# A decoder on eight cores: every engine's calls in new orders, and 18 dummy matmuls instead of 23

### What does this kernel compute?

```python
x = x + _L0_attn_ref(_layernorm(x), Wq, Wk, Wv, Wp)     # 16 heads, ternary weights, int8 activations
x = x + _L0_xattn_ref(_layernorm(x), ctx_512, ctx_512)  # 32 query heads, 8 key heads of 8
x = x + _L0_ffn_ref(_layernorm(x), ...)                 # 64 experts, top 8, and a shared one
x = x + _L1_attn_ref(_layernorm(x), w_project, w_out)   # causal, 16 heads
x = x + _L1_xattn_ref(_layernorm(x), ctx_512, Wq, w_kc_q, w_kc_kv, W_qr, W_kr, Wo)  # latent
x = x + _L1_ffn_ref(_layernorm(x), gate_w, up_w, down_w, ...)  # fp8-rounded weights, 768 wide
```

### What was edited?

No call computes anything else than before. The order of the calls changes on TensorE, ScalarE, GpSimd and VectorE, in nearly every phase, and so does the placing of the dummy matmuls. Early in TensorE's list they go from 8, 2, 7 and 2 to 4, 1, 6, 1, 1 and 2, all ahead of the first matmul of the attention; the pair in the fold is gone. One is added in the cross-attention and one in the last feed-forward network, and three of the four before the latent attention are taken out.

```diff
 (TensorE)
-            keep_warm(8, 6)
+            keep_warm(4, 6)
             weight_sums(0, 2, 0)
+            keep_warm(1, 6)
             context_T(0)
+            keep_warm(6, 6)
+            attention_xT(0)
+            keep_warm(1, 6)
+            weight_sums(2, 3, 1)
             context_T(1)
+            fold_g_piece(0)
+            keep_warm(1, 6)
+            attention_xT(1)
             keep_warm(2, 6)
-            weight_sums(2, 3, 1)
-            attention_xT(0)
-            keep_warm(7, 6)
-            attention_xT(1)
             attention_qk(0)
-            fold_g_piece(0)
             attention_qk(1)
+            fold_g_piece(1)
+            fold_t_piece(0)
             attention_v(0)
             attention_v(1)
-            fold_t_piece(0)
             weight_sums(3, 4, 2)
             fold_a_piece(0)
             qkT(0, 0)
-            fold_g_piece(1)
-            keep_warm(2, 6)
             fold_t_piece(1)
             qkT(1, 0)
+            fold_a_piece(1)
             fold_n_piece(0)
             scores(0, 0)
-            fold_a_piece(1)
...
             cross_probs_T(0, 1, 1)
+            keep_warm(1, 4)
             cross_attend(1, 0, 1)
...
-            expert_in(2)
             routing_in(0)
             routing_in(1)
+            expert_in(2)
+            routing_in(2)
+            expert_in(3)
+            expert_in(4)
...
             yT(1, 1)
-            keep_warm(1, 6)
             project_out(1, 1, wout_s)
-            keep_warm(2, 6)
             query_T(0, 1)
             keep_warm(1, 6)
             latent_queries(0, 0)
             latent_queries(0, 1)
+            query_T(1, 1)
             latent_scores(0, 0)
-            query_T(1, 1)
...
             moe_xT(1, 1)
+            keep_warm(1, 7)
             ffn_out(0)
...
 (ScalarE)
             begin()
+            magnitude(0)
             context_out(0)
+            magnitude(1)
+            magnitude(2)
             context_out(1)
-            magnitude(0)
-            magnitude(1)
             context_T(0)
-            magnitude(2)
             context_T(1)
...
 (VectorE)
             quantize_x(0)
+            quantize_x(1)
             thresholds(0, 2, 1)
             ternary(0)
             ternary(1)
             thresholds(2, 3, 2)
             query_scales()
-            quantize_x(1)
+            ternary(2)
+            head_scales(1)
             head_scales(0)
-            head_scales(1)
-            ternary(2)
             quantize_qk(0)
```

More of the change, by code:

```diff
@@ L726, in _ @@
             attention_probs_T(0, 0)
+            fold_g_piece(3)
             attention_probs_T(0, 1)
-            fold_g_piece(3)
+            fold_a_piece(2)
             attention_attend(0, 0)
-            fold_a_piece(2)
+            attention_attend(0, 1)
             fold_n_piece(2)
-            attention_attend(0, 1)
             attention_probs_T(1, 0)
@@ L762, in _ @@
             cross_scores(0, 1)
+            cross_scores(1, 1)
+            cross_attend(0, 0, 0)
             cross_attend(1, 0, 0)
-            cross_scores(1, 1)
             cross_attend(0, 0, 1)
@@ L770, in _ @@
             cross_attend(0, 1, 1)
+            fold_t_piece(6)
             cross_probs_T(1, 1, 0)
-            fold_t_piece(6)
             cross_probs_T(1, 1, 1)
+            fold_g_piece(7)
             cross_attend(1, 1, 0)
-            fold_g_piece(7)
             cross_attend(1, 1, 1)
+            fold_n_piece(6)
             moe_xT(0, 0)
@@ L789, in _ @@
             routing_T(1)
-            expert_in(2)
             routing_in(0)
             routing_in(1)
+            expert_in(2)
+            routing_in(2)
+            expert_in(3)
+            expert_in(4)
+            routing_in(3)
+            routing_in(4)
+            expert_out(0)
+            expert_in(5)
             latent_kvT(0)
             latent_kvT(1)
[L795 to L801, removed]
             expert_out(1)
             expert_out(2)
+            expert_in(6)
             routing_in(5)
-            expert_in(6)
             expert_in(7)
+            routing_in(6)
             expert_out(3)
-            expert_out(4)
-            routing_in(6)
             routing_in(7)
             expert_in(8)
+            routing_in(8)
+            expert_out(4)
             expert_out(5)
-            routing_in(8)
+            routing_in(9)
             expert_in(9)
+            expert_in(10)
             expert_out(6)
-            expert_in(10)
-            routing_in(9)
+            expert_out(7)
             expert_in(11)
-            expert_out(7)
             routing_in(10)
+            expert_out(8)
             routing_in(11)
-            expert_out(8)
             expert_in(12)
+            expert_in(13)
             routing_in(12)
-            expert_in(13)
             expert_out(9)
@@ L835, in _ @@
             expert_in(16)
+            routing_in(15)
+            routing_in(16)
+            expert_out(13)
+            expert_out(14)
             expert_in(17)
-            expert_out(13)
-            routing_in(16)
             routing_in(17)
             expert_in(18)
-            expert_out(14)
             expert_in(19)
@@ L845, in _ @@
             routing_in(18)
+            routing_in(19)
             expert_in(20)
-            routing_in(19)
+            expert_in(21)
             expert_out(17)
+            expert_in(22)
             routing_in(20)
             routing_in(21)
-            expert_in(21)
-            expert_in(22)
             expert_out(18)
-            expert_in(23)
             expert_out(19)
             routing_in(22)
+            expert_in(23)
+            expert_out(20)
             expert_in(24)
-            expert_out(20)
-            expert_out(21)
+            expert_in(25)
             routing_in(23)
             routing_in(24)
-            expert_in(25)
+            expert_out(21)
             expert_out(22)
-            expert_in(26)
-            expert_out(23)
             routing_in(25)
             routing_in(26)
+            expert_in(26)
             expert_in(27)
+            expert_out(23)
+            expert_out(24)
             expert_in(28)
-            expert_out(24)
+            routing_in(27)
             expert_out(25)
-            routing_in(27)
+            expert_out(26)
+            expert_in(29)
             routing_in(28)
-            expert_in(29)
-            expert_out(26)
             expert_in(30)
+            expert_out(27)
             routing_in(29)
-            expert_out(27)
+            expert_in(31)
+            routing_in(30)
             expert_out(28)
-            routing_in(30)
-            expert_in(31)
+            expert_in(32)
             routing_in(31)
-            expert_in(32)
             expert_out(29)
@@ L949, in _ @@
             ffn_in(8)
+            ffn_in(9)
             ffn_out(3)
@@ L1217, in _ @@
             attention_exp(0, 0)
+            head_values(0, 0, vbd)
+            fold_n_copy(1)
             attention_exp(0, 1)
-            fold_n_copy(1)
-            head_values(0, 0, vbd)
+            attention_exp(1, 0)
+            fold_t_copy(2)
             attention_copy(0, 0)
             attention_copy(0, 1)
-            fold_t_copy(2)
+            attention_exp(1, 1)
             fold_g_copy(3)
-            attention_exp(1, 0)
-            attention_exp(1, 1)
             fold_a_copy(2)
@@ L1230, in _ @@
             attention_copy(1, 1)
-            cross_values(0)
             fold_n_copy(2)
+            yT(0, 0)
             fold_t_copy(3)
-            yT(0, 0)
+            fold_g_copy(4)
             split_hi(0)
-            fold_g_copy(4)
-            cross_values(1)
+            split_hi(1)
             fold_a_copy(3)
             yT(1, 0)
-            split_hi(1)
             fold_n_copy(3)
             fold_t_copy(4)
-            split_hi(2)
-            split_hi(3)
+            cross_values(0)
+            fold_g_copy(5)
             query_T(0, 0)
-            fold_g_copy(5)
             fold_a_copy(4)
             fold_n_copy(4)
+            cross_values(1)
             query_T(1, 0)
+            cross_copy(0, 0)
+            fold_g_copy(6)
+            split_hi(2)
             fold_t_copy(5)
+            cross_copy(1, 0)
             cross_exp(0, 0, 0)
-            fold_g_copy(6)
-            cross_copy(0, 0)
-            cross_copy(1, 0)
             cross_exp(0, 0, 1)
+            split_hi(3)
+            fold_n_copy(5)
             cross_exp(1, 0, 0)
             cross_exp(1, 0, 1)
+            cross_copy(0, 1)
             fold_a_copy(5)
-            fold_n_copy(5)
-            cross_copy(0, 1)
+            split_hi(4)
+            cross_copy(1, 1)
             cross_exp(0, 1, 0)
             cross_exp(0, 1, 1)
-            cross_copy(1, 1)
+            fold_t_copy(6)
             cross_exp(1, 1, 0)
             cross_exp(1, 1, 1)
-            split_hi(4)
-            fold_t_copy(6)
+            fold_g_copy(7)
+            fold_n_copy(6)
             routed_T(0)
-            fold_g_copy(7)
```

(212 more changed lines are left out.)

67 lines of the change are left out of this document (27 added, 40 removed).

### What does the profiler show before the change?

How to read it: one execution, slowest core, us unless ns; L and a number is a source line. 1 busy time by engine, 2 the same in 40 slices (tenths; PEclk the granted TensorE clock), 3 DMA queues, 4 the chain that set the end, 5 groups by cost and what they waited for, 6 DMA issues and landing times.

```text
span 227.7 us, 4960 instructions; the slowest of 8 cores (212.7 to 227.7 us)
## 1 busy us (share of the span) xinstructions
PE 209.8 (92%) x1830; PEld 166.1 (73%) x1830; DVE 166.1 (73%) x389; ACT 124.4 (55%) x307; POOL 80.7 (35%) x110
## 2 busy tenths in 40 slices
PE   5299999999999999899959998899999899999994
PEld 1147766988875688788848887699975477888882
DVE  2389745552754897888788998999868877966873
ACT  2332345567532645786578967773527931446382
POOL 4105632511325341465324422534633101132062
PEclk9859555555557999999999999999999999999999
DMA  6999999500000074069989995200000000000001
GB/s 124 244 266 344 169 302 362 189 4 0 0 0 3 0 249 147 4 178 311 299 258 287 333 345 214 72 1 3 0 3 0 0 3 1 3 0 0 3 3 48
DMA packets 9432, 27.15 MB, mean 119 GB/s; under 512 B 1216, under 2 KB 2048, under 8 KB 8704
## 3 DMA queue, kind: packets, MB, share of 16 engines
q1 hardware_dynamic: 9120, 26.60, 38.5%
q10 hardware_dynamic: 288, 0.23, 0.4%
HBM read 26.56 MB, written 0.26 MB: 118 GB/s over the span
## 4 chain that ended last, share of the span: by engine, by line
PE 62%; DMA 10%; DVE 9%; ACT 8%; issue 5%; POOL 3%; SPq 0%; POOLq 0%; DVEq 0%; ACTq 0%
PE PS L356 8%; PE PS L583 8%; DMA stage<-experts_dram 7%; PE PS L389 4%; PE PS L617 4%; PE PS L378 4%; PE PS L398 4%; DMA wreg<-l0w_dram 3%; PE PS L646 3%; PE PS L671 3%; PE PS L408 3%; PE PS L494 3%; DVE wreg L1652 2%; PE PS L528 2%; PE PS L514 2%
## 5 line engine op out<-in xcount | busy, mean ns | idle before, releaser
L583 PE MATMUL PS<-xT_hi,wreg 128*128 128x256 f16 (+1 forms) x328 | 47.6, 252 | 4.0 <-ACT wreg L966 2.0
L1517 POOL TENSOR_TENSOR hid<-hid 128x256 f16<-128x256 f32 x33 | 28.8, 876 | 38.9 <-ACT hid L966 38.8
L583 PE MATMUL PS<-xT_lo,wreg 128*128 128x256 f16 (+1 forms) x164 | 38.4, 252 | 0.0
L583 PEld LDWEIGHTS PS<-xT_hi,wreg 128*128 128x128 f16 x328 | 29.7, 98 | 7.5 <-ACT wreg L966 2.2
L1652 DVE SCALAR_TENSOR_TENSOR wreg<-stage,wreg 128x768 f16<-128x768 f32 x33 | 32.0, 990 | 2.1 <-ACT wreg L966 2.1
L966 ACT ACTIVATE wreg<-stage 128x768 f16<-128x768 f32 x33 | 26.9, 836 | 2.5 <-DMA stage<-experts_dram 2.2
L617 PE MATMUL PS<-wreg,hid 128*128 128x256 f16 x198 | 25.7, 273 | 0.0
L966 ACT ACTIVATE hid<-hid 128x256 f16<-128x256 f32 (+1 forms) x45 | 16.9, 384 | 10.2 <-DVE hid L1874 7.4
L617 PEld LDWEIGHTS PS<-wreg,hid 128*128 128x128 f16 x198 | 18.9, 98 | 2.4 <-POOL hid L1517 0.3
L1453 POOL TENSOR_TENSOR rstds<-rstds,nhalf 128x1 f32<-128x1 f32 x12 | 6.7, 555 | 39.3 <-DVE rstds L1632 39.3
L1640 DVE TENSOR_REDUCE st<-PS 128x8 f32<-128x512 f32 x16 | 10.9, 683 | 11.4 <-PE PS L472 7.3
(11 more groups left out here) (208 smaller groups left out, 440.7 us busy)
## 6 DMA issues: line engine op xcount, KB each, us to landing
stage<-experts_dram SPq DMA_DIRECT2D x33, 384.0 KB, 6.0
wreg<-ffn_w_dram SPq DMA_DIRECT2D x6, 384.0 KB, 5.7
wreg<-wq_dram SPq DMA_DIRECT2D x2, 1024.0 KB, 20.4
wreg<-woT_dram SPq DMA_DIRECT2D x2, 1024.0 KB, 23.7
wreg<-wkcqT_dram SPq DMA_DIRECT2D x2, 768.0 KB, 19.0
wreg<-l0w_dram SPq DMA_DIRECT2D x4, 256.0 KB, 8.4
kq<-picks_dram SPq DMA_DIRECT2D x2, 512.0 KB, 4.9
wreg<-wqrT_dram SPq DMA_DIRECT2D x2, 384.0 KB, 12.5
```

The source lines that it names most:

```text
L583: last = pe.matmul(out, w16[:, w + off:w + off + P], xT[:, c, lo:hi], start=(k == 0), stop=(k == 5))
L1517: pool.tensor_tensor(b_lo[p % 2], b_h[p % 2], b_hi[p % 2], ALU.subtract).then_inc(S.h_lo, 1)
```

### How long did it take before?

| | |
|---|---|
| time, median of 3 runs (lowest to highest) | 230.78 us (230.37 to 232.21) |
| time of the profiled execution | 229.45 us |
| its span on the slowest core (core 7); all cores | 227.7 us; 212.7 to 227.7 us |
| TensorE matmul busy | 209.8 us (92%) |
| VectorE, ScalarE, GpSimd busy | 166.1 (73%), 124.4 (55%), 80.7 us (35%) |
| the chain that ended last | PE 62%, DMA 10%, DVE 9%, ACT 8%, issue 5%, POOL 3% |

### What did the forecast say?

The prediction took TensorE to bound the kernel, its clock deciding which core is last. Its terms for the slowest core summed to minus 1.3 us, from 230.8 to 229.5 us, with a range of 225.0 to 233.0 us.

### Did it help?

Faster: a run takes 7.3% less time than it did.

The kernel after took 214.03 us, the median of 4 runs (213.76 to 217.44), against 231.06 us for the kernel before (230.37 to 232.21, 4 runs). The ratio is 0.927, with a 95% interval from 0.923 to 0.931. That is 17.0 us less, outside the predicted range.

What follows compares the result with a forecast made beforehand.

Steps and rivals of the forecast that it cites:

- earlier return of the clock: In the fold: if no core stays at half clock until 72 us, the last core moves toward core 6, by several microseconds.
- The way to the other side: Fewer dummies in the fold may prolong half speed: six g-like pieces at 0.65 us extra add 3.9 us, giving 233.5 us.
- forecast of about zero for them: Dummy matmuls: first ones 0, fold pair's replacements minus 0.5 us, three late ones 0, added two some 0.5 us together.
- The opening: Early VectorE chain: quantize_x(1) ahead of the thresholds shortens it, but TensorE has fold work there; about minus 0.5 us.
- The experts: In the experts: the largest single wait, 2.0 us for the first split weights, may shrink by the new order; minus 0.8 us.
- The late dummies: Three dummies taken out late all stand in front of waits for LayerNorm and a copy: 0.

### Why was the prediction wrong?

The main cause of the gain: TensorE runs at half speed for 10 to 14 us per core instead of 17 to 55 us, because the new orders no longer hold the clock down in the attention, the fold and the cross-attention. Of the 16.1 us between the spans of the slowest cores, 12.2 us lie ahead of the first expert matmul (81.5 instead of 93.7 us). That these are nearly all the clock's, and not waits that a better order fills, shows on the fastest core of the old kernel: it was at half speed for only 17 us and reached that matmul at 80.8 us, within the 79.5 to 82.5 us of the new kernel's eight cores. The second cause is worth 3.3 us: in the experts TensorE no longer waits for VectorE to free its PSUM banks.

Three runs show what moves the clock. Putting one fold piece (a product for two heads, 2 us at half speed) back between the two score products, on TensorE alone, made the new kernel 13.4 us slower (227.46 us). Putting eight small ScalarE copies back ahead of the copies that TensorE waits for gave 218.58 us, and waits of 0.92 and 1.58 us, at which all cores fell. The old kernel with that fold piece moved ahead of the first score product and of the fold piece before it, one swap of ScalarE's copies that this needs, and the eight small copies later took 223.34 us against 233.45 us.

- **What bounds the kernel.** The prediction said that TensorE bounds it and that its clock decides which core is last. That held: the three cores of before with the longest falls were the three slowest, and the cores now lie within 3.7 us.
- **The step that failed: the clock had no term in the sum.** The prediction saw core 7 at half speed through the fold, said that only less work or an earlier return of the clock helps, and then added up dummies and waits with the clock held as it was. It named the earlier return as a lever, but only as a tail of its range. The runs put 12.2 us there. What could have been read is that the five other cores, at full speed until then, fell at 41 to 46 us, at a wait of 0.97 or 0.98 us for a ScalarE copy, and that the new ScalarE list takes the eight small copies ahead of it away. Moving those alone gave 0.978 of the time before (0.967 to 0.989).
- **The way to the other side.** The prediction feared that fewer dummies in the fold would prolong the half speed, to 233.5 us (its own terms give 233.4 us, and both lie above the 233.0 us at which its range ends). With the old 23 dummies in the new orders the kernel took 214.77 us, 0.922 of before (0.913 to 0.930), against 0.927 with the 18. The number and places of the dummies were not the lever, in either direction. The forecast of about zero for them was right.
- **The opening.** Half a microsecond was expected from quantizing the second tile's input (quantize_x(1)) ahead of the thresholds on VectorE. It did not come: the first transpose of queries and keys (qkT), behind that work, starts at 22.85 us instead of 22.80, and TensorE waits 0.64 and 1.53 us there for GpSimd. The new opening alone, with the old order behind it and the eight small copies later, took 232.93 us against 230.37 us before.
- **The experts.** This term was mis-sized: minus 0.8 us were expected from a single wait of 2.0 us for the first split weights. That wait did go, but it stood on the slowest core alone (on one other it was 1.1 us), while the stretch from the first expert matmul to the causal attention is shorter on all cores: 70.6 to 72.2 us instead of 73.4 to 75.7 us, and 3.3 us less on the slowest. What the sum left out is on every core: 2.5 to 3.2 us of waits for VectorE to finish with an expert pair (`weighed`) before TensorE may write the next into the same PSUM bank. They are gone on seven cores and 0.5 us on the eighth. With the old orders from the experts on, in the new kernel, they came back with 2.7 to 3.4 us on each core, and the stretch with 73.5 to 77.2 us.
- **The late dummies.** The three taken out ahead of the latent attention were put at zero, and that held. The causal and latent attention are 0.5 us shorter in all (45.1 instead of 45.6 us), but so they are with the three dummies put back; the new orders do that.

The Trainium skill, page "TensorE: Matmul & The Clock Gate", section "HAM oscillation — how this bites in real kernels", puts falls of the clock down to idle gaps of TensorE. The fall at 41 to 46 us in the old kernel, at a wait of under 1 us, agrees in direction. As a full account it disagrees with the old trace: core 7 was busy for 49.96 of 50 us from 24 to 74 us and stood at half speed nearly throughout. The measurement decides: idle time alone does not explain how long the clock stays down.

Open: why a return fails on some cores and not on others with the same list; how much each move is worth inside the whole change; whether it was the place of the fold piece or a wait of 0.74 us for its input that took the gain away when the piece was moved ahead of the score products without the swap on ScalarE (231.44 us against 223.34 us); and what in the old opening costs 4 to 6 us ahead of the new order (219.64 us).

### What carries over to other kernels?

Before you add up waits, lay the granted clock of all cores beside TensorE's list. Where the cores of one program differ by 15 us at equal work, look for the largest term there first: here 12.2 of the 16.1 us lay in the stretch where the clock fell. Look at what stood ahead of each fall and each return, on the cores that came back as well as on the slowest. Try the place of a single piece between two wide products before dummy matmuls, and judge it by the slowest of eight cores over several runs. For waits, read all cores and not the slowest alone: the largest wait of the slowest core stood on two cores of eight, and the small ones that were worth 3 us on all.

### What did the runs show of the hardware?

- TensorE was busy 20.00 of 20 us at a granted clock of 0.50 (core 7 before, 24 to 44 us). A busy engine is not a fast one.
- The same list on eight cores gave mean clocks from 0.896 to 0.990 and spans from 203.6 to 222.8 us in one profiled run, that of the new kernel with the fold piece back between the score products. In the new kernel the mean clock was 0.958 to 0.975 on all 8 cores in all four runs.
- Where one piece stands can keep the clock down with TensorE busy: one fold piece of 2 us between two score products, and 17 of 32 cores had a mean clock under 0.91 instead of 0 of 32. In the same profiled run a core that had only one fall, of 3 us, reached its first expert at 75.1 us, and one that was at half speed for 44 us at 92.9 us.
- In the first 6 us the granted clock reads 1.00, yet four dummies took 1.89 us, 0.47 us each, while a pair at 188.27 us in the old kernel took 0.59 us together. The granted clock as recorded does not show the slow start. The pair:

```profile
188.27 0.59 PE L365 MATMUL PS<-ones 128*128 128x512 bf16 x2
```
